# Decoder layer on eight cores: the cross queries' stacks go through DRAM instead of selection matmuls, and the orders are laid out again

### What does this kernel compute?

```python
# x, ctx: 32 x 128 x 256 float32; 16 heads of 16; all rows kept to float32 accuracy by split products
x = x + attn(layernorm(x))                   # causal self attention, Wq Wk Wv Wo
q  = (layernorm(x) @ Wq.T + bq) * 16 ** -0.5 # cross attention: queries from x
kp = ctx @ Wk.T + bk                         # keys from ctx
vp = kp @ Wv.T + bv
w  = softmax(mask + einsum("bhid,bhjd->bhij", heads(q), heads(kp)) + side)
x = x + (w @ heads(vp)) @ Wo.T + bo
x = x + bitlinear(silu(bitlinear(layernorm(x), gate)) * bitlinear(layernorm(x), up), down)
# bitlinear: weights to -1, 0, 1 times a mean size; rows rounded to 8 bit by their own maximum
```

### Which lines change?

The cross queries of each sequence are stored to a DRAM scratch in two blocks (high and low parts) and loaded in stack order by four transfers, issued by SyncE; `pick_queries` and both `stacked_queries` are gone. The transfers of the key mask and of the two side inputs move from ahead of the self parts' stores to behind the self stacks' loads. On TensorE 14 of the 17 filler matmuls move from ahead of `turn_rows(0)` to behind it, both pairs of query and key products come ahead of the first picks, `turned_scores(1, 0)` comes ahead of `plain_scores(2, 0)`, and the cross queries are computed earlier against `plain_scores(4, 0)`. The lists of ScalarE, VectorE and GpSimd are laid out anew to match; the later parts of the lists are cut here.

```diff
 
 
...
                         sp.dma_start(stack["self"][base:base + 2 * DH, which, :, 2 * T:4 * T], rows).then_inc(self_in, 16)
 
+            def cross_query_stack(u):
+
+                sp.wait_ge(q2_lo, KT * (u + 1))
+                for i, s in enumerate(BLOCKS["q"]):
+                    sp.dma_start(scratch_q2[u, i].rearrange("(p k) t -> p k t", k=KT), q2_part[:, s, :, :]).then_inc(q2_stored, 16)
+                sp.wait_ge(q2_stored, 16 * len(BLOCKS["q"]) * (u + 1))
+                for half in range(H2):
+                    for i, first in enumerate(FIRST_BLOCK["q"]):
+                        base = half * STACK + 2 * i * DH
+                        rows = scratch_q2[u, first:first + 2].rearrange("s (d a h) t -> a (s d) h t", a=H2, h=H8)[half]
+                        sp.dma_start(stack["cross"][base:base + 2 * DH, 0, :, u * T:(u + 1) * T], rows).then_inc(q2_in, 16)
+
             for j in range(PAIRS):
                 sp.dma_start(x[:, 2 * j:2 * j + 2, :], a["x"][2 * j:2 * j + 2].rearrange("b t d -> t b d")).then_inc(x_in[j], 16)
...
             sp.dma_start(bias_v[:, :], a["bv"].partition_broadcast(P)).then_inc(bias_in, 16)
-            sp.dma_start(key_neg[:, :, :], a["mask"].partition_broadcast(P)).then_inc(mask_in, 16)
-            sp.dma_start(key_col[:, :], a["mask_t"]).then_inc(mask_in, 16)
-            sp.dma_start(nan_col[:, :], a["mask_t"]).then_inc(mask_in, 16)
-            sp.dma_start(side_n[:, :, :], a["side"].rearrange("b t s -> t b s")).then_inc(side_in, 16)
-            sp.dma_start(side_t[:, :, :], a["side_t"].rearrange("b t s -> t b s")).then_inc(side_in, 16)
 
             sp.wait_ge(q_lo, PAIRS)
...
             load_self(0)
             load_self(1)
+            sp.dma_start(key_neg[:, :, :], a["mask"].partition_broadcast(P)).then_inc(mask_in, 16)
+            sp.dma_start(key_col[:, :], a["mask_t"]).then_inc(mask_in, 16)
+            sp.dma_start(nan_col[:, :], a["mask_t"]).then_inc(mask_in, 16)
+            sp.dma_start(side_n[:, :, :], a["side"].rearrange("b t s -> t b s")).then_inc(side_in, 16)
+            sp.dma_start(side_t[:, :, :], a["side_t"].rearrange("b t s -> t b s")).then_inc(side_in, 16)
             sp.dma_start(wo["wo2"][:, :, :], a["wo2"].rearrange("(k p) n -> p k n", p=P)).then_inc(misc_in, 16)
...
             load_stack("cross", 1, scratch_k2, k2_in)
-
+            cross_query_stack(0)
+            cross_query_stack(1)
             sp.wait_ge(w_clip, HALVES)
             sp.dma_start(ffn_a.rearrange("p (k n) -> p k n", n=D),
                          a["down"].rearrange("(k p) n -> p k n", p=P)).then_inc(ffn_in["down"], 16)
+            cross_query_stack(2)
+            cross_query_stack(3)
             for b in range(B):
                 if b < B - 1:
                     sp.wait_ge(out_ready, b + 1)
...
-                        pe.wait_ge(q2s_act, u - B + 1)
-                        pe.wait_ge(q2s_dve, u - B + 1)
+                        pe.wait_ge(q2_in, 16 * 2 * H2 * (u - B + 1))
                         pe.wait_ge(posn_ready, 1)
                         pe.wait_ge(ident_ready, 1)
                     elif u >= 2:
...
             def turn_query_rows(u):
                 pe.wait_ge(qr_ready, u + 1)
-                wait(pe, q2s_act, u)
+                wait(pe, qrt_ready, u)
                 if u == 0:
...
                 if u == 0:
                     pe.wait_ge(v2_full, 2)
-                wait(pe, q2s_dve, u)
+                wait(pe, q2_lo, KT * u)
                 for j in weights:
                     pe.wait_ge(size_done, HALVES * (j + 1))
...
-            def pick_queries(u):
-                pe.wait_ge(q2_lo, KT * (u + 1))
-                pick_stack(0, q2_part, (g_bank, u_bank), q2s_ps)
 
             def first_banks_out(b):
 
...
 
+            keep_clock(bank[5], 3)
+            turn_rows(0)
             keep_clock(bank[5], 14)
-            turn_rows(0)
-            keep_clock(bank[5], 3)
+            turn_rows(1)
             pair_major("wq1", 0, 0, bank[0], q_ps)
+            pair_major("wq1", 0, 1, bank[1], q_ps)
             pair_major("wk1", 1, 0, bank[2], k_ps)
+            pair_major("wk1", 1, 1, bank[3], k_ps)
             pick_self(0, 0)
-            turn_rows(1)
             pick_self(0, 1)
-            pair_major("wq1", 0, 1, bank[1], q_ps)
-            pair_major("wk1", 1, 1, bank[3], k_ps)
             plain_scores(0, 0)
-            self_value_pair(0)
-            plain_scores(0, 1)
             pick_self(1, 0)
             pick_self(1, 1)
+            plain_scores(0, 1)
+            self_value_pair(0)
             turn_max(0)
-            self_value_pair(1)
             turned_scores(0, 0)
             plain_scores(1, 0)
+            self_value_pair(1)
+            weighted_values(0, 0)
+            turned_scores(0, 1)
+            plain_scores(1, 1)
             cross_key_columns(0)
-            plain_scores(1, 1)
-            turned_scores(0, 1)
             cross_key_columns(1)
             turn_max(1)
-            weighted_values(0, 0)
+            turned_scores(1, 0)
             plain_scores(2, 0)
-            turned_scores(1, 0)
             weighted_values(0, 1)
             weighted_values(0, 2)
             weighted_values(0, 3)
+            turned_scores(1, 1)
+            weighted_values(1, 0)
             plain_scores(2, 1)
-            turned_scores(1, 1)
             turn_y(0)
+            weighted_values(1, 1)
+            project(0)
+            turn_max(2)
+            plain_scores(3, 0)
             cross_value_pair(0)
-            turn_max(2)
-            project(0)
+            weighted_values(1, 2)
+            plain_scores(3, 1)
             turned_scores(2, 0)
-            weighted_values(1, 0)
-            weighted_values(1, 1)
-            weighted_values(1, 2)
+            cross_value_pair(1)
+            turn_max(3)
             weighted_values(1, 3)
-            plain_scores(3, 0)
-            cross_value_pair(1)
+            turned_scores(2, 1)
             turn_query_rows(0)
-            plain_scores(3, 1)
-            turned_scores(2, 1)
             turn_y(1)
             cross_queries(0, (0, 1))
-            weighted_values(2, 0)
-            turn_max(3)
             project(1)
             turned_scores(3, 0)
-            pick_queries(0)
+            weighted_values(2, 0)
             weighted_values(2, 1)
             weighted_values(2, 2)
             weighted_values(2, 3)
-            plain_scores(4, 0)
+            turn_query_rows(1)
+            cross_queries(1, ())
             turned_scores(3, 1)
             turn_y(2)
-            turn_query_rows(1)
+            weighted_values(3, 0)
+            project(2)
+            plain_scores(4, 0)
+            weighted_values(3, 1)
+            weighted_values(3, 2)
+            turn_query_rows(2)
             plain_scores(4, 1)
-            cross_queries(1, ())
-            project(2)
-            weighted_values(3, 0)
-            weighted_values(3, 1)
+            cross_queries(2, ())
+            weighted_values(3, 3)
             turn_max(4)
-            pick_queries(1)
             turned_scores(4, 0)
-            weighted_values(3, 2)
...
                 act.wait_ge(q2_ps, u + 1)
+                wait(act, q2_stored, 16 * len(BLOCKS["q"]) * u)
                 for j in weights:
...
                 nc.scalar.activation(raw, raw, ACT.Copy, bias=MAGIC, scale=inv_size[:, j:j + 1]).then_inc(w_round, 1)
-
-            def stacked_queries(u):
-                act.wait_ge(q2s_ps, KT * u + 1)
-                nc.scalar.copy(picked("cross", 0, 0, u), per_head(g_bank[:, :])).then_inc(q2s_act, 1)
...
 
-            def stacked_queries(u):
-                dve.wait_ge(q2s_ps, KT * (u + 1))
-                nc.vector.tensor_copy(picked("cross", 0, 1, u), per_head(u_bank[:, :])).then_inc(q2s_dve, 1)
...
-            picked_rest(1, 0)
-            picked_rest(1, 1)
-            key_masks()
+            row_max(1, 0)
             self_value_rests(0)
-            nan_masks()
-            row_max(1, 0)
             row_max(1, 1)
-            self_value_rests(1)
             row_max(1, 2)
             row_max(1, 3)
             split_max(1)
+            cross_key_rest(0)
+            key_masks()
             cross_key_part_rest(0)
-            cross_key_rest(0)
...
```

More of the change, by code:

```diff
@@ L169, in build @@
         scratch_k2 = nc.dram_tensor("parts_k2", (2, D, TOK), F16).ap()
+        scratch_q2 = nc.dram_tensor("parts_q2", (B, len(BLOCKS["q"]), D, T), F16).ap()
         scratch_1 = [nc.dram_tensor(f"parts_{n}1", (len(BLOCKS[n]), D, 2 * T), F16).ap() for n in "qk"]
@@ L204, in build @@
         pick_ps, pick_act, pick_dve = sem("pick_ps"), sem("pick_act"), sem("pick_dve")
-        q2s_ps, q2s_act, q2s_dve = sem("q2s_ps"), sem("q2s_act"), sem("q2s_dve")
+        q2_stored, q2_in = sem("q2_stored"), sem("q2_in")
```

(290 more changed lines are left out.)

3 lines of the change are left out of this document (removed).

### What does the profiler show before the change?

The page is one execution under the profiler, slowest core; times in us unless marked ns, Lnnn a source line. Parts: engine busy times, 40 slices in busy tenths (PEclk is TensorE's granted clock), DMA queues, the critical chain, the costliest instruction groups (busy, mean ns, idle before and its releaser), DMA issues.

```text
span 134.0 us, 3413 instructions; the slowest of 8 cores (129.4 to 134.0 us)
## 1 busy us (share of the span) xinstructions
PE 116.1 (87%) x1317; PEld 80.0 (60%) x1317; DVE 96.1 (72%) x239; ACT 89.7 (67%) x177; POOL 73.6 (55%) x85
## 2 busy tenths in 40 slices
PE   5979999997089999999999999998999795889672
PEld 2349978655026876785966865875665554545440
DVE  1564756979036589475997879899397999899951
ACT  3043584498206899968988789669377784499960
POOL 4263325776604579477569489586066857403540
PEclk9999999999658999999999999998699998699999
DMA  4899674789996339800018000000000000000022
GB/s 113 209 279 269 177 219 120 162 135 197 208 327 236 124 91 157 108 0 5 0 31 277 15 0 0 0 5 0 5 0 2 0 7 0 0 0 0 0 78 78
DMA packets 12383, 12.17 MB, mean 91 GB/s; under 512 B 1552, under 2 KB 11024, under 8 KB 12240
## 3 DMA queue, kind: packets, MB, share of 16 engines
q1 hardware_dynamic: 12224, 11.90, 36.1%
q10 hardware_dynamic: 144, 0.07, 0.2%
HBM read 10.26 MB, written 1.70 MB: 89 GB/s over the span
## 4 chain that ended last, share of the span: by engine, by line
PE 61%; DVE 17%; issue 8%; ACT 6%; DMA 4%; POOL 1%; SPq 1%; ACTq 0%; DVEq 0%
PE bank L443 5%; PE bank L422 5%; DMA x<-in_x 4%; PE bank L569 4%; PE bank L488 4%; PE bank L524 4%; PE bank L518 3%; PE bank L483 3%; PE bank L399 3%; PE bank L597 3%; PE bank L480 3%; PE bank L529 2%; PE bank L414 2%; PE bank L637 2%; PE bank L513 2%
## 5 line engine op out<-in xcount | busy, mean ns | idle before, releaser
L1523 POOL TENSOR_TENSOR p_lo<-p_full,p_hi 128x512 f16<-128x512 f32 x32 | 37.5, 1179 | 27.7 <-ACT p_full L830 27.6
L824 ACT ACTIVATE p_hi<-bank 128x512 f16<-128x512 f32 x32 | 19.3, 606 | 18.6 <-PE bank L529 18.4
L1127 DVE TENSOR_REDUCE neg_max<-bank 128x4 f32<-128x512 f32 x32 | 20.7, 684 | 12.7 <-PE bank L488 12.7
L830 ACT ACTIVATE p_full<-bank 128x512 f32<-128x512 f32 x32 | 19.4, 609 | 0.0
L1567 POOL TENSOR_TENSOR c<-c,gate 128x512 f32<-128x512 f32 x5 | 6.4, 1278 | 7.3 <-ACT c L884 3.7
L483 PE MATMUL bank<-causal_bits,ident_bits 128*128 128x512 bf16 x16 | 5.2, 409 | 5.0 <-issue 4.8
L569 PE MATMUL bank<-wo,yt 128*128 128x256 f32 x32 | 9.3, 417 | 0.0
L374 PE MATMUL bank<-filler 128*128 128x512 bf16 x17 | 6.9, 582 | 1.4 <-DVE filler L1324 1.4
L513 PE MATMUL bank<-pos_hi,ident_r 128*128 128x512 f32 x16 | 7.8, 489 | 0.4 <-ACT p_full L830 0.2
L524 PEld LDWEIGHTS bank<-nm_t,head_bits 64*128 64x128 bf16 x128 | 3.8, 98 | 6.6 <-issue 6.6
L480 PE MATMUL bank<-pos_n,ident_r 128*128 128x512 f32 x16 | 5.9, 442 | 1.2 <-issue 0.9
(11 more groups left out here) (189 smaller groups left out, 346.4 us busy)
## 6 DMA issues: line engine op xcount, KB each, us to landing
w_raw<-in_gate SPq DMA_DIRECT2D x1, 1024.0 KB, 8.0
ffn_b<-in_up SPq DMA_DIRECT2D x1, 1024.0 KB, 10.0
stack_cross<-parts_k SPq DMA_DIRECT2D x8, 128.0 KB, 4.8
w_raw<-in_down SPq DMA_DIRECT2D x1, 1024.0 KB, 6.0
x<-in_x SPq DMA_DIRECT2D x2, 256.0 KB, 4.2
w_raw<-in_wk SPq DMA_DIRECT2D x2, 256.0 KB, 6.9
pick<-in_pick SPq DMA_DIRECT2D x2, 256.0 KB, 7.4
w_raw<-in_wv SPq DMA_DIRECT2D x2, 256.0 KB, 8.0
```

The lines of the kernel that those rows point to most:

```text
L824: nc.scalar.activation(p_hi[:, first:first + HG, :], rows, ACT.Exp)
L830: nc.scalar.activation(p_full[g % 2][:, :, :], rows, ACT.Exp).then_inc(exp_done, 1)
L1127: nc.vector.tensor_reduce(neg_max[:, first:first + HG], s_bank[g % 2][:, :].rearrange("p (h t) -> p h t", t=T), AXX, ALU.max, negate=True) ...
L1523: nc.gpsimd.tensor_tensor(p_lo[:, first:first + HG, :], p_full[g % 2][:, :, :], p_hi[:, first:first + HG, :], ALU.subtract).then_inc(pl_do ...
```

### How long did it take before?

| | before |
|---|---|
| median of 3 runs | 135.24 us (134.84 to 137.47) |
| the profiled execution | 135.78 us, span 134.0 us on its slowest core (core 2; the others 129.4 to 133.4) |
| TensorE (PE) busy | 116.1 us, 87% |
| VectorE (DVE) | 96.1 us, 72% |
| ScalarE (ACT) | 89.7 us, 67% |
| GpSimd (POOL) | 73.6 us, 55% |
| chain that ended last | PE 61%, DVE 17%, issue 8%, ACT 6%, DMA 4% |
| granted TensorE clock, mean of a core | 0.948 on core 2, 0.961 to 0.987 on the others |

### Did it help?

Change in run time: +9.3%.

The changed kernel takes 148.19 us (median of 4 runs, 147.18 to 148.64) against 135.39 us (134.84 to 137.47) for the kernel before: the ratio is 1.093, 95% interval 1.085 to 1.101. Medians here are over all runs, and ratios leave out runs in which one die was disturbed, so the two can differ a little.

What follows compares the result with a forecast made beforehand. TensorE was taken to bound the kernel up to about 80 us, with VectorE partly setting the pace after. About 4 us from hole, clock and fillers and 2 from picks gave 135.2 - 4 - 2 = 129.2; predicted 129.3 us, 125.5 to 133.5.

Steps and rivals of the forecast that it cites:

- The hole's 4.8 us should vanish: TensorE's wait from 32.60 to 37.41 us for the self stacks of units 2 and 3 goes, through moved transfers and unit 1's turned scores.
- 2 us of low clock: Behind TensorE's wait for the self stacks, some 2 us lost to a low clock should vanish with the wait.
- takes those 768 KB out of the way: Mask and sides, 768 KB, stand ahead of the self stacks' last loads in the queue; moving them clears the way.
- fillers of 2.5 us: The 14 moved fillers, 0.22 us each, about 3 us on TensorE; perhaps 2.5 us of it delay the first products.
- two to three of these 3.7 us should stay: Four picks of 0.9 to 1.0 us leave TensorE; two to three us remain gained, since VectorE partly sets the pace after 80 us.
- should just fit: The new stack's two stores and four loads, about 10 us, fit in about 12 us of TensorE work before unit 4's scores.
- The way to the other side: Stacks of all four sequences come some 2 us late through SyncE's shared list; TensorE stops and clocks down; 137 us.

### Why was the prediction wrong?

The main cause: the mask and side transfers, moved behind the self stacks, push the gate weights back, while ScalarE's new list comes to these weights 4.5 us earlier, and so ScalarE waits for them ahead of a copy that TensorE needs. On the slowest core the weights were issued at 35.15 us and took 14.0 us, ScalarE waited 7.3 us at their size pass, TensorE 6.0 us for the copy behind it, and then ran at a low clock. With the five transfers alone put back to their old place the kernel took 140.5 us instead of 148.2, or 1.035 times the kernel before instead of 1.093. With the transfers left where the change has them, and ScalarE's size passes over the gate and up weights moved off that spot and shortened to 128 of their 1024 columns (which also spares ScalarE 2.9 us), it took 143.5 us (140.8 in its profiled run), a ratio of 1.040.

Point by point:

- "The hole's 4.8 us should vanish": it did, but of the two reasons given one was wrong, and no time was gained. The moved transfers were not needed for it: with them put back, TensorE came to unit 2's scores at 39 to 40 us and found the stacks there. What closed the hole was the work put ahead of it and a later front (first scores at 22.1 us instead of 18.4); unit 2's scores start at 39.4 us, 2 us later than before. The "2 us of low clock" did not come back either: the slowest core's mean granted clock is 0.919, where it was 0.948.
- "takes those 768 KB out of the way": this is the step that failed. It rests on mask and sides standing ahead of the self stacks in the queue. In the trace of before they were issued from 10.5 to 12.8 us, the last had landed at 20.0 us, and the loads of the stacks were issued from 25.8 us on. So nothing was in the way, and the stacks landed no faster: 4.4 to 6.8 us as the median of a core, 5.1 to 6.2 before. With the old front in both kernels, TensorE waited 0 to 2.2 us for the stacks with the five transfers moved, and 0 to 2.9 us without. In their new place they stand ahead of the gate weights, issued soon after in the same list, and this delay was put at nothing. Before, these weights had 6 us to spare (landed at 40.3 us, used at 46.4); the change took 2.8 us by a later issue, 4.5 us by an earlier place in ScalarE's list, and up to 6 us more by a slower landing. Why the landing was that slow on one core is open.
- The front was taken for fillers of 2.5 us. The first products started at 13.6 us instead of 8.7, and the first scores at 22.1 instead of 18.4. The fillers took 5.3 us, 0.38 us each instead of the 0.22 of the estimate; the granted clock reads 1.00 there, so the reason is open. They were not all that held: the second pair's normalised rows, now ahead of the first products, were ready at 12.6 us, and TensorE's turn of them started at 13.2. With the old front put back beside the transfers the time did not fall (141.8 us against 140.5; 140.4 in its profiled run): an earlier TensorE waited for the self stacks again, 2.9 us on its slowest core, with a granted clock of 0.69 between 36 and 47 us.
- "two to three of these 3.7 us should stay", from the picks: nothing is seen of them. With transfers and front both put back, cores at a clock of 0.996 to 1.000 took 130.9 to 132.3 us, and cores of the kernel before took 129.4 to 131.4 at 0.987. Between 45 and 80 us TensorE was busy 34.2 to 34.6 of 35 us before; with the transfers put back 30.5 and 30.6 on the two cores at full clock there, and with fillers in some of its waits 32.1 to 32.7. TensorE now waits 0.3 to 1.1 us at several places of the query chain (rows, turn, copy, product), and the clock falls to half on most cores. With 12 filler matmuls in these waits the kernel, transfers put back, took 138.1 us instead of 140.5, and no core had a low clock at 62 to 78 us, where six of eight had one without. That it was the picks that had filled these waits, and not the old order, is likely but not shown.
- The stack by DRAM "should just fit": it did, and its time was overestimated. It took 6 to 7 us instead of the 10 estimated, with 2.5 us as the median landing of a load and 8.9 us between the first store and the scores, and the scores of the cross units did not wait for it. The Trainium skill (DMA: Bandwidth & Descriptors, Anatomy of one DMA — SWDGE (gpsimd) path) puts a fixed cost of about 2.0 us on a transfer that GpSimd issues, whatever its size. SyncE issued the transfers here, and of 64 KB the shortest landing was 1.8 us for a load and 1.5 us for a store over the eight cores: somewhat less, and the measurement decides.
- The way to the other side named SyncE's one list and a clock that falls, with 137 us. The list was right; what came late was not the cross stack but the gate weights, and the size was far too small (13 us over the kernel before, not 2).
- The slowest core counts. Core 2 of the changed kernel took 135.9 us, core 3 took 146.8 with the same program. A wait that is 1 us on one core and 7 on another, with a low clock behind it, goes into the metric at its worst.

The Trainium skill (TensorE: Matmul & The Clock Gate, Part 1) says that the clock is set to half or full by how busy the engine has been lately. The runs agree: between 62 and 66 us on one core the granted clock was 0.57 with the waits and 1.00 with fillers in them.

What stays open: with the transfers put back and the fillers, 138.1 us is still 1.2% over the kernel before (interval 0.4 to 2.0%). The later front is nearly 3 us on cores at full clock, and TensorE's remaining waits may add to it; the two were not separated on the slowest core. Picks put back into the new order were not tried.

### What carries over to other kernels?

Before a transfer is moved out of the way of another, read in the trace whether it is in the way: here it had landed 5.8 us before the other was issued. When transfers are moved behind the one that is waited for, look at what is issued soon after in the same list, and at the place in each engine's list where that data is first touched: a wait in front of an unrelated copy stops whoever needs the copy. Matmuls that look like overhead may fill another chain's waits; taking them out pays only if other work takes their place. On eight cores, price a transfer by its slowest landing, since the slowest core is the time.

### What was not expected of the hardware?

The same 1 MB load, issued within 1 us of the same time, took 7.6 us on one core and 14.0 us on another of the same run. Twelve filler matmuls of about 0.22 us, put into waits of 0.3 to 1.1 us, raised the slowest cores' mean clock from about 0.95 to 0.987 and shortened the kernel by 2.4 us. And putting back an earlier front gained cores at full clock nearly 3 us and the kernel nothing: on the slowest core it opened a wait of 2.9 us, and the granted clock between 36 and 47 us, around that wait, was 0.69.
